# Three sublayers of a twelve-sublayer Perceiver kernel: short programs joined, small instructions moved

## The chip, the cores and the metric

The kernel runs on one core of a Trainium2 chip. The metric is device time in microseconds (us): the median of several executions. One further execution was recorded by the hardware profiler, and all rows below come from that one.

## The reference, cut to what matters

A residual stream x of 16 sequences x 64 tokens x 256 passes through twelve sublayers, each on a layer norm of x. The change touches the first (top-k cross attention over 256 context rows), the third (an attention with a gate on its heads), the fifth (a selective scan with two norms and a small network) and the first lines of the sixth (a ternary network). Cut to these:

```python
# first sublayer, 16 heads of 16
scores = where(mask, einsum('bhqd,bhkd->bhqk', qh, kh) / 4, neg)
vals, idx = top_k(scores, 64)                  # all but the 64 best go to neg
probs = softmax(full_like(scores, neg).at[..., idx].set(vals))
# third sublayer, opening
q_norm = q / norm(q, axis=-1)                  # per head
q_scaled = (q_norm + query_embedding) * softplus(temperature)
# fifth sublayer, on src = layernorm(x)
h = mamba(ln(src, n1))                         # ends in (y * silu(z)) @ out_proj_w.T
src = src + ln(h, mnorm)
f = ln(src, n2) @ ffn_w1.T
src = src + where(f >= 0, f, 0.01 * f) @ ffn_w2.T
src = src + ln(src, n3) @ fe_w.T + fe_b
x = x + src
# sixth sublayer: weights rounded to -1, 0, 1 by their mean magnitude
```

## The kernel before

The code counts sublayers from 0: the first, third, fifth and sixth are 0, 2, 4 and 5 in its names. x lies in SBUF as 8 tiles of 128 tokens x 256. Each sublayer is a chain of programs (`nc.Block`): in one, every engine has its own list of instructions, which it takes in the order written, with semaphores between engines; at its end `clear` (L80) resets the semaphores used on SP, and the next one starts behind that. `normalize` (L131) is one such program (statistics, root on ACT, reciprocal and scaling on DVE, transposes on PE, copies back on ACT); sublayers named in `FRESH` (L41) find their statistics already made. `project` (L228) and `token_product` (L2619) are two more, `softplus` (L272) a small one.

Loads: `build` (L3631) issues x, small tables, the first weights, the context (4 MB; 16.2 us from issue to landing) and the "ahead" weights on SP's queue; the first `normalize` also issues the next weights and waits for the context. `load_mask` (L816) then is a program of its own that loads the key mask and waits for it; the first projection follows it.

Sublayer 0 (`context_attention`, L930): 32 groups, each of 4 score blocks of 128x256. Per group `best_keys` (L958 on) on DVE does 8 rounds; a round finds the 8 largest of each block (MAX8, L982) and removes them (MATCH_REPLACE8, L989). In round 0 DVE waits for all four, makes a flag, the row maximum and their product (L985, L986, L993). Between groups `attend_dve` (L618) makes the softmax factor of the group four back (L653 to L655) and scales that group's product (L660). POOL adds the mask to the next group's scores (L1024) and subtracts what was left (L1035); ACT does the exponentials (L602, L610); PE also computes keys and values of later sublayers ("ahead", L868, L875).

Sublayer 2 (`layer2_ffn`, L1537): `softplus` of the temperatures, `project` of queries and keys (8 parts of 128x512, on ACT out of PSUM), then a program that squares the queries, sums per head on PE, takes the root on ACT (L1565), and on DVE the reciprocal, the product and the scaling (L1580 to L1582) for 4 parts.

Sublayer 4 (`layer4_attn`, L2951), behind the scan: gate (L2967), `token_product`, `normalize`, scale, shift and add (L2981, L2982), `normalize`, `project` to 1024 hidden columns with a leaky product on DVE (L2988), `token_product` with the rounding of the next weights beside it (`TernaryIntegers`, L2137), `normalize`, `token_product` with three additions per tile (L2997 to L3000): nine programs. Sublayer 5 then begins with a `normalize` that makes its own statistics.

## Time and profile before

| what | us |
|---|---|
| median of 3 runs | 2897.88 |
| lowest, highest | 2891.57, 2909.93 |
| the profiled execution | 2903.89 |
| its span, first to last instruction | 2901.8 |

Busy over the span: PE 71%, DVE 72%, ACT 38%, POOL 31%; the mean granted clock of PE is 0.852 of full speed (2.4 GHz; the lower level is 1.2). PE is the matmul engine, PEld its weight load, DVE the vector, ACT the scalar engine, POOL GpSimd, and SP issues DMAs and clears semaphores. A timeline row gives the start and length of an instruction (or of several merged, x4), its line, and in brackets how long the engine was idle before it and what ended that.

### The profile page before, as it was taken

To read this page: it belongs to the slowest core of one execution; us is meant where nothing else is said; L and a number is where in the kernel's file an instruction comes from. 1 tells how busy PE (TensorE), PEld (TensorE's weight loads), DVE (VectorE), ACT (ScalarE), POOL (GpSimd) and SP (SyncE) were. 2 spreads that over 40 slices of the span, in tenths; PEclk is the share of its full clock that TensorE was granted. 3 is DMA by queue.
4 is the path that set the end of the run, shared out by engine and by line. 5 is a ranking of instruction groups with operands and counts; after the bars stand their busy time and mean duration, and the time that the engine had idled before them with its cause. 6 is when DMAs were issued, how large, how long until landed. Compare 5 with 4: busy or idle time off the path is not lost. (4 is left out here: it accounts for less than half of the span.)

```text
span 2901.8 us, 40970 instructions
## 1 busy us (share of the span) xinstructions
PE 2073.4 (71%) x14436; PEld 1399.7 (48%) x14436; DVE 2076.2 (72%) x5343; ACT 1109.5 (38%) x2393; POOL 900.9 (31%) x615
## 2 busy tenths in 40 slices
PE   5567777777758487985648478888886676466668
PEld 3355555555547276851125356447785454121135
DVE  3999999999954465657983856663443345798984
ACT  2334343444323225644322446532332344433322
POOL 2222222222104020005840022054330031498960
PEclk9788888888868788997888789999996789688989
DMA  4111111111110005530000033000000200000000
GB/s 178 55 59 62 59 59 62 51 69 60 57 42 2 32 3 227 206 127 0 0 0 1 10 106 110 27 0 1 1 1 17 68 20 31 0 1 0 0 0 15
DMA packets 41763, 131.89 MB, mean 45 GB/s; under 512 B 4448, under 2 KB 10720, under 8 KB 35680
## 3 DMA queue, kind: packets, MB, share of 16 engines
q1 hardware_dynamic: 41568, 129.36, 12.1%
q8 instruction: 114, 1.87, 0.3%
q14 instruction: 81, 0.66, 0.1%
HBM read 82.16 MB, written 47.19 MB: 45 GB/s over the span
## 5 line engine op out<-in xcount | busy, mean ns | idle before, releaser
L2907 POOL TENSOR_TENSOR sub_drive<-sub_delta_u,xn_tok 128x512 f32<-128x512 f32 x192 | 403.6, 2142 | 52.4 <-ACT xn_tok L2888 52.4
L989 DVE MATCH_REPLACE8 sub_topk_work<-sub_topk_best,sub_topk_work 128x256 f32<-128x256 f32 x896 | 356.8, 411 | 0.0
L2876 PE MATMUL banks<-sub_state_out,ident 128*128 128x512 f32 x384 | 251.7, 745 | 141.7 <-DVE sub_state_out L2927 140.7
L2917 DVE TENSOR_TENSOR_SCAN sub_state<-sub_decay,sub_drive 128x512 f32<-128x512 f32 x192 | 318.9, 1663 | 19.0 <-POOL sub_drive L2907 19.0
L982 DVE MAX8 sub_topk_best<-sub_topk_work 128x8 f32<-128x256 f32 x896 | 313.1, 413 | 0.0
L1035 POOL TENSOR_TENSOR sub_probs<-sub_probs,sub_topk_work 128x1024 f32<-128x1024 f32 x32 | 75.5, 2361 | 582.7 <-ACT sub_topk_work L610 582.7
L2876 PEld LDWEIGHTS banks<-sub_state_out,ident 128*128 128x128 f32 x384 | 68.7, 217 | 298.0 <-DVE sub_state_out L2927 295.9
L2894 ACT ACTIVATE sub_decay<-sub_delta,sub_neg_a 128x504 f32 x192 | 133.4, 713 | 161.1 <-DVE sub_state L2917 161.1
L487 PE MATMUL banks<-fold,sub_own_out 128*128 128x64 f32 x64 | 21.8, 443 | 209.3 <-DVE sub_own_out L660 209.3
L868 PE MATMUL banks<-ctx_feat,weights 128*128 128x256 f32 x512 | 149.4, 445 | 11.0 <-ACT weights L909 11.0
L875 PE MATMUL banks<-weights,ctx_feat 128*128 128x512 f32 x256 | 132.4, 644 | 11.5 <-ACT weights L909 11.5
L868 PEld LDWEIGHTS banks<-ctx_feat,weights 128*128 128x128 f32 x512 | 113.7, 228 | 30.3 <-ACT weights L909 11.8
L909 ACT COPY weights<-banks 128x512 f32<-128x512 f32 x128 | 74.5, 582 | 139.9 <-PE banks L868 80.1
L2927 DVE TENSOR_TENSOR sub_state_out<-sub_state,banks 128x512 f32<-128x512 f32 x192 | 125.6, 656 | 0.0
L487 PEld LDWEIGHTS banks<-fold,sub_own_out 128*128 128x128 f32 x64 | 15.8, 307 | 227.6 <-DVE sub_own_out L660 227.6
L221 PE MATMUL banks<-ident,xn_tok 128*128 128x128 f32 x208 | 47.6, 421 | 103.0 <-DVE xn_tok L175 103.0
L250 PE MATMUL banks<-xn_feat,weights 128*128 128x512 f32 x160 | 82.9, 684 | 26.3 <-PEq L84 26.3
L2869 PE MATMUL banks<-sub_bc_split,sub_row_pick 96*128 x128 | 49.1, 478 | 64.1 <-PEq L84 58.5
L221 PEld LDWEIGHTS banks<-ident,xn_tok 128*128 128x128 f32 x208 | 41.8, 222 | 110.0 <-DVE xn_tok L175 109.6
L577 ACT ACTIVATE sub_oT<-banks,weights 128x64 f32<-128x64 f32 x32 | 10.1, 314 | 220.7 <-PE banks L487 220.7
L3285 POOL TENSOR_TENSOR weights<-weights 128x512 f32<-128x512 f32 x40 | 43.0, 1092 | 138.5 <-ACT weights L3436 110.8
L875 PEld LDWEIGHTS banks<-weights,ctx_feat 128*128 128x128 f32 x256 | 51.9, 212 | 59.8 <-issue 42.4
(554 smaller groups left out, 5150.2 us busy)
## 6 DMA issues: line engine op xcount, KB each, us to landing
kv<-weights SPq DMA_DIRECT2D x144, 256.0 KB, 2.0
sub_kv_pairs<-kv SPq DMA_DIRECT2D x32, 1024.0 KB, 5.2
kv<-weights SPq DMA_DIRECT2D x16, 512.0 KB, 2.6
sub_kv_pairs<-kv SPq DMA_DIRECT2D x16, 512.0 KB, 3.6
ctx_feat<-in_ctxT SPq DMA_DIRECT2D x1, 4096.0 KB, 16.2
sub_kv_pairs<-kv SPq DMA_DIRECT2D x16, 256.0 KB, 3.9
sub_ctx_rows<-in_ctx SPq DMA_DIRECT2D x1, 4096.0 KB, 14.3
weights<-in_w SPq DMA_DIRECT2D x1, 3771.0 KB, 20.6
```

The lines of the kernel that those rows point to most:

```text
L221: last = nc.tensor.transpose(k.banks[:, CHUNKS * h + c, t * P:(t + 1) * P], k.xn[:, 4 * h + t, c * P:(c + 1) * P], k.ident[:, :])
L250: last = nc.tensor.matmul(k.banks[0:m, n % 4, :], w[:, c, col:col + m], src[:, c, h * BANK:(h + 1) * BANK], start=(c == 0), stop=(c == chu ...
L868: last = nc.tensor.matmul(out, self.wk3[:, c, f:f + P], k.ctxT[:, c, keys], **flags)
L875: last = nc.tensor.matmul(bank, k.ctxT[:, c, part], self.wv3[:, c, n % 2 * BANK:(n % 2 + 1) * BANK], **flags)
L982: step(nc.vector.max(best[:, i, :], src[:, i, :]))
L989: step(nc.vector.match_replace(work[:, g % 2, i, :], best[:, i, :], src[:, i, :], NEG))
L1035: nc.gpsimd.tensor_tensor(a.probs[:, g % 2], a.probs[:, g % 2], work[:, g % 2], ALU.subtract).then_inc(k.sem("picked_ready"), 1)
L2876: nc.tensor.matmul(k.banks[:, c, :], k.ident[:, :], part[:, i % NP, :], start=(n == 0), stop=(n == STATES - 1)).then_inc(k.sem("parts_used ...
L2894: nc.scalar.activation(decay[:, i % NB, :].rearrange("p (b s) -> p b s", s=SEQ)[:, :, 1:], delta[:, c, cols].rearrange("p (b s) -> p b s", ...
L2907: nc.gpsimd.tensor_tensor(drive[:, i % ND, :], du[:, c, cols], brow[:, n % (AHEAD + 1), :], ALU.mult).then_inc(k.sem("drive_ready"), 1)
L2917: nc.vector.tensor_tensor_scan(state[:, i % NS, :], decay[:, i % NB, :], drive[:, i % ND, :], 0.0, ALU.mult, ALU.add).then_inc(k.sem("scan ...
L2927: nc.vector.tensor_tensor(part[:, m % NP, :], state[:, m % NS, :], c_bank(n), ALU.mult).then_inc(k.sem("parts_ready"), 1)
```

## The change

The key mask is loaded in front of "ahead" and only POOL waits for it. In sublayer 0's loop the flag, the row maximum, their product, the row sum and the factor are made by POOL; DVE keeps a reciprocal, one group earlier. In sublayer 2 the three programs of the opening become one, and root and reciprocal become a logarithm and an exponential on ACT. In sublayer 4 the nine programs become one, `inner_tail`, in two halves of four tiles; ACT takes the roots, POOL the biases and the additions to x. Its last step makes sublayer 5's statistics (`FRESH`). Helpers of `inner_tail` that are not shown do what their names say: `turn` transposes on PE, `back` returns them on ACT, `unit` is one of 16 hidden parts (128x512), `branch` one w2 tile, `normed` a reciprocal and four scalings.

```diff
-FRESH = {2, 4, 7, 8, 9, 10, 11}
+FRESH = {2, 4, 5, 7, 8, 9, 10, 11}
...
             act.wait_ge(k.sem("topk_step"), 64 * (g + 1))
+            act.wait_ge(k.sem("leftmax_ready"), g + 1)
...
+        g = s - a.out_lag + 1
+        if a.topk and 0 <= g < n:
+            dve.wait_ge(k.sem("rowsum_ready"), g + 1)
+            nc.vector.reciprocal(a.rowsum[:, g, :], a.rowsum[:, g, :]).then_inc(k.sem("inverse_ready"), 1)
         g = s - a.out_lag
         if 0 <= g < n:
             w = len(a.groups[g][4])
-            dve.wait_ge(k.sem("picked_ready" if a.topk else "exp_ready"), g + 1)
-            if a.topk:
-                link(nc.vector.tensor_tensor(a.rowsum[:, g, 0:w], a.rowsum[:, g, 0:w], a.leftsum[:, g, 0:w], ALU.subtract))
-            link(nc.vector.reciprocal(a.rowsum[:, g, 0:w], a.rowsum[:, g, 0:w]))
-            link(nc.vector.tensor_tensor(a.factor[:, g, 0:w, :], a.rowsum[:, g, 0:w].unsqueeze(2).broadcast_to([P, w, 2]),
-                                         k.hmask64[:, :].unsqueeze(1).broadcast_to([P, w, 2]), ALU.mult))
+            dve.wait_ge(k.sem("factor_ready" if a.topk else "exp_ready"), g + 1)
+            if not a.topk:
+                link(nc.vector.reciprocal(a.rowsum[:, g, 0:w], a.rowsum[:, g, 0:w]))
+                link(nc.vector.tensor_tensor(a.factor[:, g, 0:w, :], a.rowsum[:, g, 0:w].unsqueeze(2).broadcast_to([P, w, 2]),
+                                             k.hmask64[:, :].unsqueeze(1).broadcast_to([P, w, 2]), ALU.mult))
...
-def load_mask(k, mask8, name):
-    with k.nc.Block() as block:
-
-        @block.sync
-        def _(sp):
-            sp.dma_start(mask8[:, :], k.dram[name]).then_inc(k.sem("mask_loaded"), 16)
-            sp.wait_ge(k.sem("mask_loaded"), 16)
-    k.clear()
...
+            mask8 = k.key_mask
...
-                    src = work[:, g % 2] if r else sc
+                    src, eight = (work[:, g % 2], best) if r else (sc, first[:, g % 2])
+                    if r == 0 and g >= 2:
+                        dve.wait_ge(k.sem("rowmax_ready"), g - 1)
                     for i in range(4):
                         if g or r:
                             settled(3)
-                        step(nc.vector.max(best[:, i, :], src[:, i, :]))
-                    if r == 0:
-                        settled(0)
-                        nc.vector.tensor_scalar(some[:, :], best[:, :, 0], NEG, None, ALU.is_gt)
-                        nc.vector.tensor_scalar(a.rowmax[:, g, :], best[:, :, 0], -a.scale, None, ALU.mult).then_inc(k.sem("rowmax_ready"), 1)
+                        step(nc.vector.max(eight[:, i, :], src[:, i, :]))
                     for i in range(4):
                         settled(3)
-                        step(nc.vector.match_replace(work[:, g % 2, i, :], best[:, i, :], src[:, i, :], NEG))
-                    if r == 0:
-
-                        dve.wait_ge(k.sem("rowmax_ready"), g + 1)
-                        nc.vector.tensor_tensor(a.leftmax[:, g, :], a.rowmax[:, g, :], some[:, :], ALU.mult)
+                        step(nc.vector.match_replace(work[:, g % 2, i, :], eight[:, i, :], src[:, i, :], NEG))
...
+                    for s in range(len(a.groups) + 3):
...
+                        if s < len(a.groups):
+
+                            pool.wait_ge(k.sem("topk_step"), 64 * s + 4)
+                            top = first[:, s % 2, :, 0]
+                            if s:
+                                pool.wait_ge(k.sem("leftmax_ready"), s)
+                            nc.gpsimd.tensor_scalar(some[:, :], top, NEG, None, ALU.is_gt).then_inc(k.sem("some_ready"), 1)
+                            nc.gpsimd.tensor_scalar(a.rowmax[:, s, :], top, -a.scale, None, ALU.mult).then_inc(k.sem("rowmax_ready"), 1)
+                            pool.wait_ge(k.sem("some_ready"), s + 1)
+                            pool.wait_ge(k.sem("rowmax_ready"), s + 1)
+                            nc.gpsimd.tensor_tensor(a.leftmax[:, s, :], a.rowmax[:, s, :], some[:, :], ALU.mult).then_inc(k.sem("leftmax_ready"), 1)
+                        if 1 <= s <= len(a.groups):
 
                             g = s - 1
                             pool.wait_ge(k.sem("left_ready"), g + 1)
                             nc.gpsimd.tensor_tensor(a.probs[:, g % 2], a.probs[:, g % 2], work[:, g % 2],
                                                     ALU.subtract).then_inc(k.sem("picked_ready"), 1)
+                            nc.gpsimd.tensor_tensor(a.rowsum[:, g, :], a.rowsum[:, g, :], a.leftsum[:, g, :], ALU.subtract).then_inc(k.sem("rowsum_ready"), 1)
+                        if s >= 3:
+
+                            g = s - 3
+                            pool.wait_ge(k.sem("inverse_ready"), g + 1)
+                            nc.gpsimd.tensor_tensor(a.factor[:, g, :, :], k.hmask64[:, :].unsqueeze(1).broadcast_to([P, 4, 2]),
+                                                    a.rowsum[:, g, :].unsqueeze(2).broadcast_to([P, 4, 2]), ALU.mult).then_inc(k.sem("factor_ready"), 1)
...
-        softplus(k, [(w["temp"], heat[:, 0, :], heat[:, 1, :])])
...
-        project(k, [(w[n], c * P, o[:, c, :], w[bn][:, c:c + 1], ACT.Identity)
-                    for n, bn, o in (("wq", "bq", qT), ("wk", "bk", kT)) for c in range(CHUNKS)])
...
+                for m in range(n_parts):
+                    part(m, "wq", m, "query_ready")
+                part(0, "wk", n_parts, "key_ready")
+                for m, (c, h) in enumerate(parts):
+                    pe.wait_ge(k.sem("squares_ready"), m + 1)
+                    nc.tensor.matmul(k.banks[:, m, :], w["same16"], sq[:, c, cols(h)], start=True, stop=True).then_inc(k.sem("norm_in_psum"), 1)
+                    if m + 1 < n_parts:
+                        part(m + 1, "wk", n_parts + m + 1, "key_ready")
...
+                for m, (c, h) in enumerate(parts):
+                    act.wait_ge(k.sem("query_ready"), m + 1)
+                    nc.scalar.activation(qT[:, c, cols(h)], k.banks[:, m, :], ACT.Identity, bias=w["bq"][:, c:c + 1]).then_inc(k.sem("query_out"), 1)
+                    nc.scalar.activation(sq[:, c, cols(h)], k.banks[:, m, :], ACT.Square, bias=w["bq"][:, c:c + 1]).then_inc(k.sem("squares_ready"), 1)
+                act.wait_ge(k.sem("heat_low"), 1)
+                nc.scalar.activation(e, e, ACT.Ln, bias=1.0).then_inc(k.sem("heat_log"), 1)
+                for m, (c, h) in enumerate(parts):
+                    act.wait_ge(k.sem("norm_in_psum"), m + 1)
+                    nc.scalar.activation(sq[:, c, cols(h)], k.banks[:, m, :], ACT.Ln).then_inc(k.sem("norm_log"), 1)
+                for m, (c, h) in enumerate(parts):
+                    act.wait_ge(k.sem("norm_log"), m + 1)
+                    nc.scalar.activation(sq[:, c, cols(h)], sq[:, c, cols(h)], ACT.Exp, scale=-0.5).then_inc(k.sem("norm_inverse"), 1)
...
+                for m, (c, h) in enumerate(parts):
+                    dve.wait_ge(k.sem("key_ready"), m + 1)
+                    last = nc.vector.tensor_scalar(kT[:, c, cols(h)], k.banks[:, n_parts + m, :], w["bk"][:, c:c + 1], None, ALU.add)
+                dve.wait_ge(k.sem("heat_log"), 1)
+                link(nc.vector.tensor_tensor(low, low, e, ALU.add))
+                link(nc.vector.scalar_tensor_tensor(w["temp"], w["temp"], 0.0, low, ALU.max, ALU.add))
+                for m, (c, h) in enumerate(parts):
+                    dve.wait_ge(k.sem("norm_inverse"), m + 1)
+                    link(nc.vector.tensor_tensor(qT[:, c, cols(h)], qT[:, c, cols(h)], sq[:, c, cols(h)], ALU.mult))
+                    nc.vector.tensor_scalar(qT[:, c, cols(h)], qT[:, c, cols(h)], w["qe"][:, c:c + 1], w["temp"][:, c:c + 1], ALU.add, ALU.mult)
...
+            gated_product(0)
+            gated_product(1)
+            turn(1, 0, 4)
+            for n in range(7):
+                unit(n)
+            turn(1, 1, 6)
+            for n in range(7, 2 * nh):
+                unit(n)
+                if n == 9:
+                    pe.wait_ge(k.sem("norm1_back"), 4)
+                    ints.pe(pe)
+            for t in range(6):
+                branch(t)
+            pe.wait_ge(k.sem("hidden_copied"), 2 * nh)
+            turn(2, 0, 0)
+            branch(6)
+            end(0)
+            branch(7)
+            pe.wait_ge(k.sem("norm2_back"), 2)
+            turn(2, 1, 0)
+            end(1)
...
+            root(0, 0)
+            root(1, 0)
+            back(1, 0, 4, w["n2g"], w["n2b"])
+            root(0, 1)
+            for n in range(5):
+                copy(n)
+            root(1, 1)
+            copy(5)
+            copy(6)
+            back(1, 1, 6, w["n2g"], w["n2b"])
+            copy(7)
+            act.wait_ge(k.sem("gated_ready"), 2)
+            ints.act(act)
+            for n in range(8, 2 * nh):
+                copy(n)
+            root(2, 0)
+            back(2, 0, 0, w["n3g"], w["n3b"])
+            root(2, 1)
+            back(2, 1, 0, w["n3g"], w["n3b"])
+
+        @block.gpsimd
+        def _(pool):
+            pool.wait_ge(k.sem("gated_ready"), 2)
+            for h in range(2):
+                nc.gpsimd.tensor_tensor(s[:, 4 * h:4 * h + 4, :], s[:, 4 * h:4 * h + 4, :], w["mb"].unsqueeze(1).broadcast_to([P, 4, D]),
+                                        ALU.add).then_inc(k.sem("s_biased"), 1)
+            pool.wait_ge(k.sem("norm1_turned"), 2)
+            nc.gpsimd.tensor_tensor(k.x[:, :, :], k.x[:, :, :], w["feb"].unsqueeze(1).broadcast_to([P, TILES, D]), ALU.add).then_inc(k.sem("x_biased"), 1)
+            pool.wait_ge(k.sem("x_biased"), 1)
+            for t in range(TILES):
+                pool.wait_ge(k.sem("branch_added"), t + 1)
+                nc.gpsimd.tensor_tensor(k.x[:, t, :], k.x[:, t, :], s[:, t, :], ALU.add).then_inc(k.sem("stream_added"), 1)
...
+            def stream(h):
+
+                inverse(0, h)
+                dve.wait_ge(k.sem("s_biased"), h + 1)
+                for t in half(h):
+                    last = nc.vector.scalar_tensor_tensor(k.xn[:, t, :], product(t), mv[:, 0, t, 0:1], w["mg"], ALU.subtract, ALU.mult)
+                link(last)
+                for t in half(h):
+                    last = nc.vector.scalar_tensor_tensor(s[:, t, :], k.xn[:, t, :], rate[:, 0, t:t + 1], s[:, t, :], ALU.mult, ALU.add)
+                link(last)
+                for t in half(h):
+                    last = nc.vector.bn_stats(stat[:, 1, t, :], s[:, t, :])
+                link(last)
+                variance(1, h)
...
+            def end(t):
+                dve.wait_ge(k.sem("end_ready"), t + 1)
+                dve.wait_ge(k.sem("stream_added"), t + 1)
+                nc.vector.tensor_tensor(k.x[:, t, :], k.x[:, t, :], k.banks[:, 4 + t % 2, 0:D], ALU.add).then_inc(k.sem("end_added"), 1)
+                dve.wait_ge(k.sem("end_added"), t + 1)
+                nc.vector.bn_stats(k.stats[:, t, :], k.x[:, t, :])
+
+            for h in range(2):
+                cols = slice(h * BANK, (h + 1) * BANK)
+                nc.vector.tensor_tensor(u[:, :, cols], u[:, :, cols], z[:, :, cols], ALU.mult).then_inc(k.sem("gated_ready"), 1)
+            product_stats(0)
+            product_stats(1)
+            variance(0, 0)
+            stream(0)
+            product_stats(2)
+            normed(1, 0)
+            product_stats(3)
+            variance(0, 1)
+            stream(1)
+            dve.wait_ge(k.sem("norm1_turned"), 1)
+            normed(1, 1)
+            for n in range(10):
+                leaky(n)
+            ints.scales(dve, link)
+            for n in range(10, 2 * nh):
+                leaky(n)
+            for t in range(4):
+                branch(t)
+                if t < 3:
+                    ints.dve(dve, link, t)
+            variance(2, 0)
+            branch(4)
+            dve.wait_ge(k.sem("norm1_turned"), 2)
+            normed(2, 0)
+            ints.dve(dve, link, 3)
+            branch(5)
+            ints.dve(dve, link, 4)
+            branch(6)
+            for t in half(0):
+                end(t)
+            ints.dve(dve, link, 5)
+            branch(7)
+            variance(2, 1)
+            normed(2, 1)
+            for t in half(1):
+                end(t)
...
+        k.mask_loaded = ctx.enter_context(nc.semaphore("key_mask_loaded"))
+        entry = ExitStack()
+        k.key_mask = k.sb(entry, "key_mask", [P, BATCH * CTX], U8)
...
                 sp.dma_start(k.ctxT[:, :, :], dram["ctxT"].rearrange("(c p) n -> p c n", p=P)).then_inc(rest, 16)
+                sp.dma_start(k.key_mask[:, :], dram["mask_xattn"]).then_inc(k.mask_loaded, 16)
                 n = dram["ahead"].shape[1]
                 sp.dma_start(k.weights[1][:, AHEAD_AT:AHEAD_AT + n], dram["ahead"]).then_inc(k.ahead_loaded, 16)
```

## Rows read from the trace of the kernel before

**Rows 1.** Windows by stage: start:end, length, busy PE, PEld, DVE, ACT, POOL, clock, DMA
```profile
51.10:827.70 776.60, 547.12 (x2228) 406.86 (x2226) 772.38 (x3293) 305.42 (x814) 192.47 (x128) 0.83 0.16 60
...
967.00:1012.30 45.30, 21.55 (x40) 9.02 (x40) 18.58 (x15) 14.35 (x20) 0.20 (x1) 0.75 0.00 0
...
1492.20:1617.70 125.50, 85.48 (x290) 59.65 (x290) 64.58 (x154) 21.86 (x35) 0.00 (x0) 0.81 0.00 1
```

**Rows 2.** DMA issues: target<-source, queue, count, KB each, us from issue to landing
```profile
sub_key_mask<-in_mask_xattn SPq DMA_DIRECT2D x1, 512.0 KB, 9.0
```

**Rows 3.** Timeline, start: start us, length us, engine, line, operation, count, [idle before <-releaser]
```profile
20.94 0.33 SPq L821 DMA_DIRECT2D sub_key_mask<-in_mask_xattn  x1
...
30.67 1.19 PE L250 MATMUL banks<-xn_feat,weights 128*128 128x512 f32 x1 [14.96 <-PEq L84]
```

**Rows 4.** Timeline of DVE, one boundary between two groups of the top-k loop
```profile
412.68 0.16 DVE L653 TENSOR_TENSOR sub_rowsum<-sub_rowsum,sub_left_sum 128x4 f32<-128x4 f32 x1
...
413.49 1.39 DVE L982 MAX8 sub_topk_best<-sub_masked_scores 128x8 f32<-128x256 f32 x4
...
416.72 1.40 DVE L982 MAX8 sub_topk_best<-sub_topk_work 128x8 f32<-128x256 f32 x4
...
419.60 0.74 DVE L982 MAX8 sub_topk_best<-sub_topk_work 128x8 f32<-128x256 f32 x2
```

**Rows 5.** Timeline of POOL and DVE, the group after that
```profile
433.36 2.34 POOL L1024 TENSOR_TENSOR sub_masked_scores<-sub_masked_scores,sub_key_low 128x1024 f32<-128x1024 f32 x1
...
437.69 0.42 DVE L982 MAX8 sub_topk_best<-sub_masked_scores 128x8 f32<-128x256 f32 x1
```

**Rows 6.** Timeline, the third sublayer's opening
```profile
965.58 0.69 DVE L184 COPY xn_feat<-banks 128x512 f32<-128x512 f32 x1 [1.50 <-PE banks L221]
...
968.80 1.28 ACT L288 ACT_TABLE_LOAD   x1
...
969.07 0.20 POOL L294 TENSOR_TENSOR sub_heat<-sub_heat 128x2 f32<-128x2 f32 x1 [27.25 <-DVE sub_heat L300]
...
971.57 16.35 PE L250 MATMUL banks<-xn_feat,weights 128*128 128x512 f32 x32 [6.02 <-PEq L84]
...
975.35 0.69 ACT L260 ACTIVATE sub_qT<-banks,weights 128x512 f32<-128x512 f32 x1 [5.05 <-PE banks L250]
...
993.22 3.35 DVE L1580 RECIPROCAL sub_q_squares<-sub_q_squares 128x512 f32<-128x512 f32 x1 [22.53 <-ACT sub_q_squares L1565]
...
996.60 0.69 DVE L1581 TENSOR_TENSOR sub_qT<-sub_qT,sub_q_squares 128x512 f32<-128x512 f32 x1
...
1011.03 0.55 DVE L1582 TENSOR_SCALAR sub_qT<-sub_qT,weights 128x512 f32<-128x512 f32 x1
```

**Rows 7.** Timeline, the end of the first sublayer and the program behind it
```profile
834.10 2.34 POOL L1035 TENSOR_TENSOR sub_probs<-sub_probs,sub_topk_work 128x1024 f32<-128x1024 f32 x1 [15.59 <-ACT sub_topk_work L610]
...
834.92 1.54 DVE L653 TENSOR_TENSOR sub_rowsum<-sub_rowsum,sub_left_sum 128x4 f32<-128x4 f32 x1
...
854.46 1.41 DVE L151 BATCH_NORM_STATS2 ln_stats<-x_tok 128x6 f32<-128x256 f32 x4 [2.93 <-PEq L84]
```

**Rows 8.** Timeline of DVE and ACT, the fifth sublayer's tail and the sixth's opening
```profile
1492.24 2.29 DVE L2967 TENSOR_TENSOR sub_u<-sub_u,sub_z 128x2048 f32<-128x2048 f32 x1 [1.10 <-PEq L84]
...
1534.40 0.60 ACT L260 ACTIVATE sub_leaky_hidden<-banks 128x512 f32<-128x512 f32 x1 [4.59 <-PE banks L250]
...
1561.11 0.60 ACT L260 ACTIVATE sub_leaky_hidden<-banks 128x512 f32<-128x512 f32 x1 [1.12 <-PE banks L250]
...
1571.96 0.42 DVE L2991 TENSOR_TENSOR sub_inner_stream<-sub_inner_stream,banks 128x256 f32<-128x256 f32 x1 [3.05 <-PE banks L2630]
...
1575.43 0.42 DVE L2991 TENSOR_TENSOR sub_inner_stream<-sub_inner_stream,banks 128x256 f32<-128x256 f32 x1 [3.04 <-PE banks L2630]
...
1616.57 0.42 DVE L3000 TENSOR_TENSOR x_tok<-x_tok,sub_inner_stream 128x256 f32<-128x256 f32 x1
...
1617.69 1.41 DVE L151 BATCH_NORM_STATS2 ln_stats<-x_tok 128x6 f32<-128x256 f32 x4 [0.70 <-PEq L84]
```

225 lines of the change are left out of this document (157 added, 68 removed).

## The prediction

> **What bounds the kernel now.** I first read the page's busy shares: no engine is full over the span, so each sublayer has its own limit and the change must be priced stage by stage. Next came the windows by stage [rows 1]. In sublayer 0's top-k loop DVE is busy for 772.38 of 776.60 us: DVE's instruction list is the time there, and only what leaves DVE counts. In the third sublayer's opening DVE works 18.58 and PE 21.55 of 45.30 us, and in the fifth sublayer's tail PE 85.48 and DVE 64.58 of 125.50: these are chains of short programs in which the engines take turns. Then I read the DMA issues and the timeline at the start. The key mask is issued at 20.94 and takes 9.0 us to land [rows 2], so it lands at 29.9, and the first projection starts at 30.67 after 14.96 us of idle PE [rows 3]: the mask's program holds everything back. Last came the timelines of the loop, the opening and the tail, for the terms below.
>
> **Sublayer 0, the mask.** The load moves ahead of "ahead" on SP's queue and the program that waits for it goes. The program in front still waits for the context, which stays in front of the mask in the queue; so the projection can start near 21.0, where the mask is issued today, instead of 30.67: 9.6 us. Only POOL waits for the mask now, in front of its first group, some 16 us later. "ahead" and the next weights, behind the mask, shift by the 0.5 MB that the mask itself moves. If the mask shared bandwidth with the context instead of queueing behind it, it would cost up to 2.0 us (0.5 MB at the context's 4 MB in 16.2 us), so 7.6 to 9.7.
>
> **Sublayer 0, the loop.** Round 0 of a group lasts 3.23 us (413.49 to 416.72) and an ordinary round 2.88 (416.72 to 419.60) [rows 4]. The wait for the best eight and three small instructions are the difference; with them on POOL round 0 should be an ordinary one: 0.35 us x 32 groups = 11.2. Between two groups four small instructions take 0.81 us (412.68 to 413.49), 0.20 each because each waits for the one before. Two remain, and the reciprocal no longer has a waiter right behind it on DVE: 0.21 for the product and between 0 and 0.20 for the reciprocal; I take 0.10, as for an instruction that is followed at once. That saves 0.50 on 29 groups (three run after the loop's last round): 14.5. What must hide the moved work is POOL: its mask addition ends at 433.36 + 2.34 = 435.70 and DVE needs it at 437.69 [rows 5], 1.99 us of slack in the tightest kind of group. Two of the moved instructions (row sum, factor) run in front of that addition; a small one on POOL takes 0.20 [rows 6], so about 0.5 with their waits, and the shorter period takes 0.85 more: 0.6 is left, and DVE stays full. Behind the last group I charge 1.6 us: POOL's last subtraction (834.10, 2.34 us) now stands in front of a factor that DVE used to make for itself while it ran [rows 7], and PE's fold and transposes queue behind that; the bounds are 0 and 2.6. Five more semaphores to clear: the gap behind this program, with some thirty, is 2.93 us [rows 7], behind one with three 0.70 [rows 8], so 0.08 each at most; I take 0.3. Net 23.8; bounds 18 (POOL's slack used up in every other group) and 29 (all of both differences).
>
> **The third sublayer's opening.** Today normalizing ends at 966.27, the projection starts at 971.57 behind the small temperature program, its first part is out 3.78 us later, and the last of four groups of reciprocal, product and scaling ends at 1011.58 [rows 6]. Afterwards PE starts about 0.9 behind normalizing, at 967.2. A part costs 3.8 us, then an estimated 2.5 (between its neighbours), then 1.78 (the mean of the tail's 16 like parts, 1534.40 to 1561.11 [rows 8]): the four query parts are out by 977.1, the first key part at 978.8. From there a norm product (half of the columns, 0.89) and a key part alternate, and the fourth norm is out at 987.7. ACT's two readings of a part (0.69 each) fit into PE's 1.78 and its logarithms follow PE; the last ends at 988.4. A table load of 1.28 and 0.6 for the first exponential bring 990.3. DVE's copies of the keys are done by then, and four times 0.69 + 0.55 end at 995.3. The reciprocals, four of 3.35 us, are gone from the path. That is 16.3 us; nine more semaphores cost 0.5: 15.8. Bounds: 13 (0.3 us for each of some ten hand-overs that I gave nothing) and 18.
>
> The table load is where a stated rule and a row part. The row shows a load of its own in front of the logarithm, directly behind an exponential [rows 6], so I charge one in each direction. The Trainium skill, "ScalarE: Activation LUTs", section on table sets, says that one set holds exponential and logarithm and that a logarithm and an exponential behind it need a single load; by that this part would save 17.1 instead of 15.8 and the sum would be 79.7 instead of 78.4. The case's row speaks for two sets; the order logarithm, then exponential is not in it.
>
> **The fifth sublayer's tail.** Today it runs from 1492.24 to 1616.99, 124.75 us [rows 8]. The new chain, in us from its start: the first half of the gate 1.2 (half of 2.29), four product tiles (half a part each: two slow ones of 1.9, two of 0.89) 6.8, statistics, aggregates, root and reciprocal 8.9, twelve DVE instructions of 128x256 at about 0.36 (four of this size take 1.41) and an aggregate 13.8, then the other pair's statistics, four normalizing ones, transposes and ACT's return 18.5. Half 1 follows on DVE while PE is in the 16 hidden parts: the first two 3.8 and 2.5, the next five 1.78 each to 33.7, the second turn 1.0, three more parts to 40.0, a stop until ACT has the two weight sums (an estimated 4.1 us, at most eight times the 0.60 of 512 columns, started behind the eighth copy) at 41.6, six parts to 52.3. The DVE part of these is shorter than PE's. Each w2 tile takes 3.47 (1571.96 to 1575.43): six to 73.1, a turn 1.0, the seventh tile 77.6, four end tiles at 0.9 81.2, the eighth tile 84.7. Behind it stand in a row: addition, statistics, aggregate, root, reciprocal, normalizing, transposes and return, 0.8 + 1.2 + 2.2 + 1.4, 90.3; four end tiles, the first two slow, with DVE's last addition 96.5. This saves 28.2; 26 more semaphores cost at most 2.1, I take 1.5: 26.7. The half of each normalization that is hidden lies under PE's parts; if in-order queues undo that cover twice (5 us a time), and hand-overs take 3 more, the saving is 14; with every wait hidden PE's own 85.5 us of today [rows 1] would remain, which saves 37 net.
>
> **The sixth sublayer's opening.** Its eight statistics go into the tail's end, where they are priced: two groups of 1.41 [rows 8] less the root they partly hid: 2.5 (1.4 to 2.8).
>
> **Sum.** 9.6 + 23.8 + 15.8 + 26.7 + 2.5 = 78.4. The profiled execution took 2903.89 us (span 2901.8 and 2.1 around it), so it becomes 2825.5; it lies 6.0 above the median of the runs, 2897.88, from which 2819.5 follows.
>
> **Rivals.** (a) POOL's work blocks DVE in the tail. For it: the row sum that takes 0.16 us [rows 4] took 1.54 beside POOL's subtraction and ended with it [rows 7]. The tail gets about 14 us of such POOL work (six times the 2.34 of 1024 elements), beside DVE's leaky, stream and rounding instructions. If all of it lands on the path: 2833. Against it: the largest piece lies beside the leaky products, which wait for PE. The Trainium skill, "GPSIMD Engine Reference", Specifications, states this sharing for DVE instructions with two SBUF inputs or in a two-port mode; by that rule the trace's row is the regular case and the time is the 2833 of this paragraph at worst. (b) The joined tail leaves PE at the lower of its two clock levels, 1.2 GHz, in the hidden parts and w2 tiles: 16 x 1.78 + 8 x 3.47 = 56 us more, 2876. Against it: the granted clock in the tail is 0.81 with all its gaps [rows 1], and the gaps go. (c) The mask is not what held the projection: 2829. Against it: the landing at 29.9. (d) Slower than before: POOL paces the top-k loop. Its chain in front of the next group's mask addition is in order, so any excess over the 2.0 - 0.85 us of slack is paid in each tight group, which is every other one. At 10 us for the moved work that is 8.85 x 16 = 142, so 2961; it decides against the change from 78.4 / 16 + 1.15 = 6 us, some twelve times the 0.5 that I count.
>
> **Chances.** The forecast case 0.80, (a) 0.11, (b) 0.03, (c) 0.04, (d) 0.02. The smallest sum of the bounds is 7.6 + 18 + 13 + 14 + 1.4 = 54.0, the largest 9.7 + 29 + 18 + 37 + 2.8 = 96.5: 2801 to 2844; the runs scatter by some 10 us around their median, so the range is 2798 to 2846, and it holds (a) and (c). A measurement of this kernel tells about 1%, 29 us, from no change. Faster by over 1%: 0.95, all but (b) and (d). Within 1%: (b), 0.03. Slower: 0.02.
>
> **What would show it.** Right: the projection at 21; round 0 as long as the others and about 0.3 us between groups; DVE without idle time in the loop, now some 750 us long; the first inverse exponential about 24 us behind normalizing; a tail of 95 to 100 us with PE's parts and tiles back to back. Wrong: DVE idle in front of a group's first MAX8 (d); rounding or leaky instructions drawn out beside POOL (a); hidden parts of 3.5 us (b); ACT's root or return waiting behind copies in the tail, which would cost more than I gave.

## The result, and the profile after

Measured: 2820.76 us (median of 4 executions, 2812.80 to 2822.24), against 2903.90 for the kernel before (now 4 executions, 2891.57 to 2909.93). The ratio is 0.9713, 95% interval 0.9672 to 0.9755; forecast were 2819.5 us and faster by over 1%. The profiled execution took 2822.24 us (span 2820.4); for it the sum had given 2825.5.

So close a total proves little, since errors can cancel. The test is the span cut at the same events in both profiles:

| stretch | before | after | gain | forecast |
|---|---|---|---|---|
| start to the first projection | 30.67 | 20.27 | 10.4 | 9.6 |
| from there to the second sublayer | 823.74 | 799.53 | 24.2 | 23.8 |
| second sublayer (not edited) | 105.21 | 98.46 | 6.8 | 0 |
| third: normalizing's end to the attention | 46.06 | 28.92 | 17.1 | 15.8 |
| from there to the fifth's tail (not edited) | 479.91 | 483.02 | -3.1 | 0 |
| fifth's tail, to the sixth's first program | 125.41 | 98.07 | 27.3 | 26.7 |
| sixth: to its first reading of the normalized tiles | 7.77 | 4.86 | 2.9 | 2.5 |
| from there to the end (not edited) | 1276.38 | 1280.62 | -4.2 | 0 |

The third's normalization, left out, is 6.65 in both. The edited stretches gained 82.0 where 78.4 was forecast; those without an edit moved by 6.8, -3.1 and -4.2, together -0.6. Each forecast term is right to within 1.3 us (to within 1.8 against a second profile of the changed kernel, shown below, in which the tail took 100.51). That the total is right too needs the second fact: three changes that nothing in the forecast explains happen to cancel.

The windows of the changed kernel that answer to [rows 1] (top-k loop, third sublayer's opening, fifth's tail; same columns):

```profile
41.31:792.60 751.29, 551.10 (x2228) 410.42 (x2226) 751.07 (x3143) 305.13 (x814) 223.17 (x284) 0.84 0.17 62
924.91:953.83 28.92, 19.34 (x40) 8.31 (x40) 8.08 (x15) 13.98 (x22) 0.19 (x2) 0.85 0.01 4
1436.85:1534.92 98.07, 81.10 (x290) 55.78 (x290) 60.22 (x143) 21.08 (x35) 15.67 (x11) 0.91 0.00 1
```

In the loop DVE is busy for 751.07 of 751.29 us: still its list and nothing else. The opening's DVE work is 8.08 us, without four reciprocals. In the tail PE is busy for 81.10 of 98.07 us, where it was 85.48 of 125.50: the engines' turns have become overlap, and the mean granted clock is 0.91 instead of 0.81.

The timeline rows of the changed kernel that answer to [rows 2 to 8] (start, length, engine, line, operation, idle time before):

```profile
4.23 0.47 SPq L3933 DMA_DIRECT2D key_mask<-in_mask_xattn  x1
...
20.27 2.04 PE L250 MATMUL banks<-xn_feat,weights 128*128 128x512 f32 x2 [5.19 <-PEq L84]
...
391.56 0.19 DVE L652 RECIPROCAL sub_rowsum<-sub_rowsum 128x4 f32<-128x4 f32 x1
391.65 0.28 DVE L664 TENSOR_TENSOR sub_own_out<-banks,sub_own_factor 128x128 f32<-128x128 f32 x1
391.83 1.42 DVE L978 MAX8 sub_topk_first<-sub_masked_scores 128x8 f32<-128x256 f32 x4
...
394.71 1.41 DVE L978 MAX8 sub_topk_best<-sub_topk_work 128x8 f32<-128x256 f32 x4
...
411.42 2.35 POOL L1014 TENSOR_TENSOR sub_masked_scores<-sub_masked_scores,sub_key_low 128x1024 f32<-128x1024 f32 x1
...
415.13 1.10 DVE L978 MAX8 sub_topk_first<-sub_masked_scores 128x8 f32<-128x256 f32 x3
...
798.14 2.34 POOL L1036 TENSOR_TENSOR sub_probs<-sub_probs,sub_topk_work 128x1024 f32<-128x1024 f32 x1 [15.10 <-ACT sub_topk_work L611]
800.44 0.20 POOL L1038 TENSOR_TENSOR sub_rowsum<-sub_rowsum,sub_left_sum 128x4 f32<-128x4 f32 x1
...
819.84 1.41 DVE L151 BATCH_NORM_STATS2 ln_stats<-x_tok 128x6 f32<-128x256 f32 x4 [3.22 <-PEq L84]
...
924.22 0.69 DVE L184 COPY xn_feat<-banks 128x512 f32<-128x512 f32 x1 [1.51 <-PE banks L221]
...
925.72 10.76 PE L1574 MATMUL banks<-xn_feat,weights 128*128 128x512 f32 x20 [1.54 <-PEq L84]
...
945.72 1.28 ACT L1604 ACT_TABLE_LOAD   x1
947.01 1.15 ACT L1604 ACTIVATE sub_q_squares<-sub_q_squares 128x512 f32<-128x512 f32 x2
...
952.03 0.55 DVE L1626 TENSOR_SCALAR sub_qT<-sub_qT,weights 128x512 f32<-128x512 f32 x1
...
1436.85 1.23 DVE L3223 TENSOR_TENSOR sub_u<-sub_u,sub_z 128x1024 f32<-128x1024 f32 x1 [1.10 <-PEq L84]
...
1455.84 2.08 PE L3059 MATMUL banks<-xn_feat,weights 128*128 128x512 f32 x2 [1.54 <-ACT xn_feat L3118]
...
1487.41 1.90 PE L3070 MATMUL banks<-weights,sub_leaky_hidden 128*128 128x256 f32 x8
...
1525.19 1.22 PE L3080 MATMUL banks<-weights,xn_feat 128*128 128x256 f32 x2 [1.54 <-ACT xn_feat L3118]
...
1531.95 0.43 DVE L3219 BATCH_NORM_STATS2 ln_stats<-x_tok 128x6 f32<-128x256 f32 x1
...
1534.96 0.45 DVE L154 BATCH_NORM_AGGREGATE ln_meanvar<-ln_stats 128x2 f32<-128x6 f32 x5 [2.59 <-PEq L84]
```

The mask is issued at 4.23 and PE projects at 20.27 [rows 2, 3]. Round 0 lasts 2.88 us (391.83 to 394.71) as the others do, and 0.27 lies between two groups (391.56 to 391.83) [rows 4]. POOL's mask addition ends at 413.77, 1.36 us ahead of the MAX8 that needs it [rows 5]; in the tightest group of this profile it is 0.96 (556.71 to 557.67). Behind the loop the row sum stands behind POOL's last subtraction [rows 7]. In the opening the first exponential starts 22.1 us behind normalizing (924.91 to 947.01), after a table load of its own; the last scaling ends at 952.58 [rows 6]. In the tail PE begins the hidden parts 19.0 us after the gate, the w2 tiles 50.6 after it, the last end tiles 88.3 after it, and DVE ends at 95.5 [rows 8].

### The profile page after: what moved, and what is told of

It reads as the page before. It is cut to its first block and busy times, and to the rows that moved or that the text cites. A ratio compares the mean times of both kernels' runs of the same rounds, so it can differ in the third digit from the quotient of the medians.

```text
span 2820.4 us, 40890 instructions
## 1 busy us (share of the span) xinstructions
PE 2068.9 (73%) x14436; PEld 1397.3 (50%) x14436; DVE 2033.8 (72%) x5163; ACT 1106.3 (39%) x2393; POOL 948.2 (34%) x786
## 5 line engine op out<-in xcount | busy, mean ns | idle before, releaser
L487 PEld LDWEIGHTS banks<-fold,sub_own_out 128*128 128x128 f32 x64 | 15.8, 307 | 200.9 <-DVE sub_own_out L664 200.9
L221 PE MATMUL banks<-ident,xn_tok 128*128 128x128 f32 x176 | 40.1, 421 | 75.4 <-DVE xn_tok L175 75.4
L981 DVE MATCH_VALUE_LOAD sub_topk_work<-sub_topk_best,sub_topk_work 128x8 f32 x896 | 79.7, 89 | 0.0
L1014 POOL TENSOR_TENSOR sub_masked_scores<-sub_masked_scores,sub_key_low 128x1024 f32<-128x1024 f32 x32 | 75.1, 2348 | 6.0 <-ACT sub_masked_scores L594 4.8
```

What stands on the lines that cost most here:

```text
L981: step(nc.vector.match_replace(work[:, g % 2, i, :], eight[:, i, :], src[:, i, :], NEG))
L1014: nc.gpsimd.tensor_tensor(sc, sc, low[:, b, :].unsqueeze(1).broadcast_to([P, 4, CTX]), ALU.add).then_inc(k.sem("masked_ready"), 1)
```

## The experiments

All start from the changed kernel. Two readings are given of each: the median, and the length of the edited stretch in the profile.

**The changed kernel once more**, with no edit.

> The changed kernel once more, nothing edited. In its first profile the second sublayer, whose code the change does not touch, lasted 98.46 us at a mean granted clock of 0.86, against 105.21 us at 0.78 before; the eleventh and twelfth lasted 6.5 us longer than before. Theory: such differences come with the execution; the first, third and fifth sublayers repeat within 1 us, the second may come anywhere from 98 to 106, the total is 2813 to 2830. Rival: they belong to the change, by what runs ahead of those stages; then the second sublayer is again 98 to 99 us and the last two again 590 us together.

Measured: 2824.49 us (2822.09 to 2825.11), ratio 0.9727 (0.9692 to 0.9761). The opening is 28.92 again, the first sublayer (from one weight load to the next) 810.85 after 810.30, the tail 100.51 after 98.07. The second sublayer took 100.50; the last three 119.22 + 470.73 = 589.95, after 119.28 + 470.78. So the theory holds for the second sublayer, and the rival for the end: there the profile repeats to 0.1 us. The tail's 2.4 us are more than the 1 us that the theory allowed the edited sublayers. More on this below.

**The mask's program back.**

```diff
+            with nc.Block() as block:
+
+                @block.sync
+                def _(sp):
+                    sp.dma_start(mask8[:, :], k.dram["mask_xattn"]).then_inc(k.mask_loaded, 16)
+                    sp.wait_ge(k.mask_loaded, 16)
...
-                sp.dma_start(k.key_mask[:, :], dram["mask_xattn"]).then_inc(k.mask_loaded, 16)
```

> The key mask again in a program of its own behind the first normalization, all else as changed. Theory: the first projection starts near 30.5 us instead of 20.27, so the kernel loses 9.6 to 10.4 us and nothing else moves. Rival (c) of the prediction, the mask was not what held the projection: the projection still starts at 21 us, loss 0.

The timeline of this kernel's start:

```profile
20.21 0.33 SPq L954 DMA_DIRECT2D key_mask<-in_mask_xattn  x1
...
29.63 2.05 PE L250 MATMUL banks<-xn_feat,weights 128*128 128x512 f32 x2 [14.74 <-PEq L950]
```

The projection starts at 29.63 instead of 20.27, 9.36 later: rival (c) is dead. Yet the median, 2827.10 (2825.92 to 2830.22), is only 2.6 us above that of the run without an edit, 2824.49, with which all medians of this section are compared. The missing 7 us are in stretches without an edit. Profile against profile, the second, third, fifth and tenth sublayers and the last two are 16.0 us shorter together (the last two 465.95 instead of 470.73), and the fourth, seventh and eighth 8.2 longer (the seventh 156.26 instead of 151.25).

**The five small instructions of the loop back on DVE** (that part of the diff reversed).

> The five small instructions of the top-k loop back on DVE, all else as changed. Theory: DVE's list is the loop's time, so the loop goes from 751 back to 776 us and the first sublayer gains 24 us (23.8 in the prediction). Rival: part of the 25 us came from the earlier start or from the clock (PE shares the loop); then the loop comes back to less than 770 us.

The window of this kernel's loop, first MAX8 to the product behind the last round (columns as in [rows 1]):

```profile
40.53:818.47 777.94, 547.18 (x2228) 407.15 (x2226) 773.36 (x3296) 305.17 (x814) 192.35 (x128) 0.84 0.16 60
```

777.94 us instead of 751.29, and the first sublayer 834.88 instead of 810.85: 24.0, as forecast. PE is busy for 547 us in one and 551 in the other and its clock is 0.84 in both, so the clock had no share. The median, 2844.60, is 20.1 above: the last two sublayers took 465.94 once more.

**The third sublayer's opening back to three programs** (that part of the diff reversed).

> The third sublayer's opening as three programs with root and reciprocal, all else as changed. Theory: the stretch from the end of normalizing to the first instruction of the attention goes from 28.9 us back to 45.3 or more, a loss of 15.8 (prediction) to 17.1 us (profiles). Rival: a part of the gain was the granted clock, 0.75 before and 0.86 after in this stretch; then the loss is 12 us or less.

From normalizing to the attention 46.68 us instead of 28.92: 17.8, no less than the profiles had shown. The rival is out: the projection starts at the lower clock in both (a granted clock of 0.50 while its first part takes 3.79 us). The median is 2832.66, 8.2 above; the third sublayer as a whole lost 13.7, the rest of it having taken 4.1 less, and the last two sublayers took 465.98.

**The fifth sublayer's nine programs back, the sixth making its own statistics** (those parts of the diff reversed).

> The fifth sublayer's tail as nine programs again, the sixth sublayer making its own statistics, all else as changed. Theory: fifth and sixth sublayer together lose the 26.7 + 2.5 = 29.2 us of the prediction or up to the 32 that the two profiles show from the tail's first instruction to the end of the sixth sublayer. Rival: part of that was the clock (0.81 in the tail before, 0.93 after); then PE's hidden parts and w2 tiles at the same clock leave a loss of 22 us or less.

From the gate to the sixth sublayer's first reading 133.30 us; in the changed kernel 102.93 in its first profile and 105.37 in the second: 28 to 30 us. PE is busy for 85.58 us in this tail at a clock of 0.81, 4.5 more than in the changed one's first profile (0.91): at most so much of the gain is PE's own time on a higher clock, the rest is overlap. The median is 2849.39, 24.9 above.

The four losses by stretch are 9.4 + 24.0 + 17.8 + 27.9 (second profile) = 79.1; by medians 2.6 + 20.1 + 8.2 + 24.9 = 55.8. Whoever had the medians alone would say that the parts overlap and that the mask is worth 2.6 us. Against the changed kernel's first four executions (2820.76) the same medians give 6.3 + 23.8 + 11.9 + 28.6 = 70.7: the sum of medians hangs on which series it is taken from.

**The joined opening with root and reciprocal**: what joining alone is worth.

```diff
-                    ...(sq[:, c, cols(h)], k.banks[:, m, :], ACT.Ln)...
...
-                    ...(sq[:, c, cols(h)], sq[:, c, cols(h)], ACT.Exp, scale=-0.5)...
+                    ...(sq[:, c, cols(h)], k.banks[:, m, :], ACT.Sqrt)...
...
+                    link(nc.vector.reciprocal(sq[:, c, cols(h)], sq[:, c, cols(h)]))
```

> The third sublayer's opening stays one program, but each norm is a root on ACT and a reciprocal of 3.35 us on DVE again. Theory: the four reciprocals start behind DVE's last key copy, 0.3 us before the present end of the logarithms, and 4 x (3.35 + 0.73 + 0.46) = 18.2 us follow, so the opening ends 11 us later; of the 17.1 us of this part the joining is worth 6 and logarithm and exponential 11. Rival: joining alone does it, the reciprocals hide beside PE's key parts: 0 to 3 us later.

DVE's timeline in this opening:

```profile
944.69 0.75 DVE L1616 TENSOR_SCALAR sub_kT_all<-banks,weights 128x512 f32<-128x512 f32 x1 [1.82 <-PE banks L1574]
...
945.74 3.35 DVE L1622 RECIPROCAL sub_q_squares<-sub_q_squares 128x512 f32<-128x512 f32 x1
949.13 0.69 DVE L1623 TENSOR_TENSOR sub_qT<-sub_qT,sub_q_squares 128x512 f32<-128x512 f32 x1
949.86 0.55 DVE L1624 TENSOR_SCALAR sub_qT<-sub_qT,weights 128x512 f32<-128x512 f32 x1
950.32 3.34 DVE L1622 RECIPROCAL sub_q_squares<-sub_q_squares 128x512 f32<-128x512 f32 x1
...
963.56 0.55 DVE L1624 TENSOR_SCALAR sub_qT<-sub_qT,weights 128x512 f32<-128x512 f32 x1
```

Behind the last key copy come four times 3.35 + 0.69 + 0.55, and the attention starts 39.97 us behind normalizing: 11.05 later, as expected. Of this part's 17.1 us joining is worth 6.1 and the logarithm 11.0. Median 2829.79.

**All four norm products ahead of the last key parts.**

```diff
-                    if m + 1 < n_parts:
-                        part(m + 1, "wk", n_parts + m + 1, "key_ready")
+                for m in range(1, n_parts):
+                    part(m, "wk", n_parts + m, "key_ready")
```

> In the joined opening PE makes all four norm products before the last three key parts instead of between them. Theory: ACT's logarithms wait for PE (1.88 to 1.98 us idle before each of the last three), so they end near 941 instead of 945.7, and with DVE's key copies then last (near 944) the opening ends 3 to 4.5 us earlier. Rival: the key parts bound the end (DVE scales behind the last key copy): 1 us or less.

Its timeline, as far as it shows the new order:

```profile
929.47 8.82 PE L1574 MATMUL banks<-xn_feat,weights 128*128 128x512 f32 x20 [1.54 <-PEq L84]
...
938.13 1.45 PE L1583 MATMUL banks<-sub_q_squares,weights 128*128 128x512 f32 x3
...
942.38 1.28 ACT L1604 ACT_TABLE_LOAD   x1
...
946.91 0.75 DVE L1619 TENSOR_SCALAR sub_kT_all<-banks,weights 128x512 f32<-128x512 f32 x1 [0.97 <-PE banks L1574]
...
952.24 0.55 DVE L1626 TENSOR_SCALAR sub_qT<-sub_qT,weights 128x512 f32<-128x512 f32 x1
```

ACT's logarithms no longer wait between PE's key parts, and the table load behind them starts 13.7 us after normalizing (928.66 to 942.38) instead of 20.8 (924.91 to 945.72). DVE's last key copy sets the end now. The attention starts 25.38 us behind normalizing instead of 28.92, within the 3 to 4.5 us that were expected, but only in part for the reason given. PE's first 20 matmuls, which no edit touches, take 8.82 us here and 10.76 in the changed kernel (925.72): the granted clock over the first part of the projection is 1.00 here and 0.50 there, in both profiles. Two other runs, with the opening as changed, had this start as well, "own statistics" and "loop undone"; PE's first row in the former:

```profile
927.32 8.82 PE L1574 MATMUL banks<-xn_feat,weights 128*128 128x512 f32 x20 [1.54 <-PEq L84]
```

Their openings took 26.98 us. So 1.9 of the 3.5 us are the clock, and the new order is worth 1.6. Median 2822.71 (2815.29 to 2824.92), which shows nothing: the second sublayer took 101.90 in its profile.

**The weight sums at the tail's start.**

```diff
+            act.wait_ge(k.sem("gated_ready"), 2)
+            ints.act(act)
             root(0, 0)
...
-            act.wait_ge(k.sem("gated_ready"), 2)
-            ints.act(act)
             for n in range(8, 2 * nh):
```

> ACT takes the two weight sums of 128x2048 at the tail's start, where it is idle for 7 us, instead of behind the eighth copy. Theory: PE's stop of 1.2 us before the small product of the sums goes, so the tail gets 1.0 to 1.5 us shorter. Rival: PE catches up nothing because the w2 tiles wait for something else: 0. Other rival: the sums delay ACT's first root, 1 to 4 us longer.

From the first hidden part to the first w2 tile 31.80 us, where the changed kernel has 31.57 in one profile and 33.14 in the other. PE's stop is gone, but its start on the lower clock moves this stretch by as much. Counted from PE's second turn, behind that start, the stretch to the first w2 tile is 16.64 us (1473.63 to 1490.27) where both profiles of the changed kernel have 18.05 (1469.36 to 1487.41 in the first): 1.4 gained, as expected. Median 2826.32 (2820.68 to 2829.47).

**Both.**

> Both improvements: in the third sublayer all four norm products before the last key parts, in the fifth sublayer ACT's two weight sums at the tail's start. Theory: 3.5 us less in the opening (25.4 us from normalizing to the attention) and 1 to 2 less in the tail, so 4.5 to 5.5 us in these stages; in the total only if the stages without edits keep their clock, otherwise anything from 0 to 10 us less than the changed kernel. Rival: the stages give it back and the total is that of the changed kernel, ratio 0.9725.

PE's timeline around the small product of the weight sums, first in the changed kernel's second profile, then with both edits:

```profile
1474.76 5.40 PE L3059 MATMUL banks<-xn_feat,weights 128*128 128x512 f32 x12
1481.35 0.35 PE L2204 MATMUL banks<-weights 128*128 128x2 f32 x2 [1.18 <-ACT sub_z L2199]
```

```profile
1474.46 0.28 PE L2204 MATMUL banks<-weights 128*128 128x2 f32 x2
1474.60 10.55 PE L3059 MATMUL banks<-xn_feat,weights 128*128 128x512 f32 x24
```

The 1.18 us of waiting for ACT are gone; 30.52 us from the first hidden part to the first w2 tile (16.63 from the second turn), the attention of the third sublayer again 25.38 us behind normalizing, the tail 97.25. Median 2818.19 (2813.47 to 2822.34, 5 executions), ratio 0.9714 (0.9693 to 0.9735), against 2824.49 and 0.9727 (0.9692 to 0.9761): better by 1.6 us of order in the opening (PE's first 20 matmuls took 8.82 us again) and by 1.4 in the tail, not separable by the total.

**Forty more small POOL instructions per group of the loop.**

```diff
+                        if 1 <= s < len(a.groups) - 1:
+                            for i in range(40):
+                                nc.gpsimd.tensor_tensor(spare[:, i, :], a.leftmax[:, s - 1, :], a.leftmax[:, s - 1, :], ALU.subtract)
```

> Forty more small POOL subtractions (0.15 us each behind one another, 6.0 us) in every group of the top-k loop, in front of the next group's mask addition, their results unused. In the changed kernel's profile the addition ends 1.36 us before DVE's first MAX8 in one group and 4.3 us before it in the next, by turns. Theory, rival (d)'s mechanism: the excess over this slack is paid, 4.6 us in each of 15 tight groups and 1.7 in each of 15 loose ones, so the loop goes from 751 to about 845 us and DVE idles in front of each group; that is enough to lose all that the change gained. Rival: the addition can slip further back without cost (it is two groups ahead); 0 to 10 us. Other rival: the prediction's own slack, 0.6 us and tight groups alone: 81 us.

The timeline of a tight group, and the view of DVE's waits (us in total, times, longest):

```profile
441.66 0.26 DVE L664 TENSOR_TENSOR sub_own_out<-banks,sub_own_factor 128x128 f32<-128x128 f32 x1
446.53 0.75 DVE L979 MAX8 sub_topk_first<-sub_masked_scores 128x8 f32<-128x256 f32 x2 [4.61 <-POOL sub_masked_scores L1015]
...
444.15 2.34 POOL L1015 TENSOR_TENSOR sub_masked_scores<-sub_masked_scores,sub_key_low 128x1024 f32<-128x1024 f32 x1
```

```profile
DVE sub_topk_first L979 <- POOL sub_masked_scores L1015: 81.9, 15, 25.5
```

DVE idles for 4.61 us in front of MAX8, the expected 4.6, and the mask addition releases it. Such waits come 14 times, in all 81.9 less the 25.5 of the loop's start (which the changed kernel has too): 56.4. The loose groups pay nothing, but for 1.1 us in one: POOL's subtraction starts 13.4 us ahead of their first MAX8 instead of 9.3 (405.12 to 418.54, in the changed kernel 382.53 to 391.83), since the group before was late for DVE and not for POOL. The loop grew by 67.4 (751.02 to 818.41) where 94 was expected, and the first sublayer by 66.9; what is left is another thing that the line view shows, of the changed kernel and then of this one (count, ns at least, median, most):

```profile
L804 DVE TENSOR_TENSOR x_tok<-sub_branch,x_tok x8: 424/461/1299, 250.5 to 816.2; 128x256 f32<-128x256 f32 x8
```

```profile
L804 DVE TENSOR_TENSOR x_tok<-sub_branch,x_tok x8: 424/2634/2654, 258.7 to 883.3; 128x256 f32<-128x256 f32 x8
```

The addition of the branch to x, two SBUF inputs on DVE, is drawn out to 2.63 us and more in five of its eight executions, which all start within POOL's 128x512 products of the query heads (L678): 9.7 us by the group's busy time (13.6 against 3.9). In the changed kernel it meets their end at most and takes up to 1.30. The loop's MAX8 and MATCH_REPLACE8, with one large input, stay at 0.41. Median 2890.13, ratio 0.9966 (0.9954 to 0.9979): 6 us of POOL work take back 66 of the 76 us by which the changed kernel is faster, nearly what rival (d) had. The prediction left 0.6 us of slack in the tightest group, where 0.96 is measured, and mostly 1.0 to 2.1 in the others of its kind; so its 81 us were too dear, and so was the 94 of this run's theory, which charged the loose groups too.

**The tail without POOL's addition of the last bias to x**, which is missing from the result.

```diff
-            nc.gpsimd.tensor_tensor(k.x[:, :, :], k.x[:, :, :], w["feb"]...).then_inc(k.sem("x_biased"), 1)
-            pool.wait_ge(k.sem("x_biased"), 1)
```

> POOL's one addition of the last bias to x (128x2048) is left out of the fifth sublayer's tail, and so that bias is missing from the result. In the changed kernel's profiles it takes 5.92 us, and the leaky instructions beside it 1.06 us instead of 0.69. Theory: the leaky instructions are back at 0.69, which takes 3 us of DVE's work away, and the tail is as long as it was (95.5 to 98 us), since PE sets the end. Rival (a) of the prediction: the 3 us were on the path and the tail gets 2 to 3 us shorter, below 94 us.

DVE's leaky instructions in the changed kernel (second profile; with POOL's addition), then without the addition:

```profile
1472.95 8.52 DVE L3206 SCALAR_TENSOR_TENSOR sub_leaky_hidden<-sub_leaky_hidden 128x512 f32<-128x512 f32 x8
1481.71 1.29 DVE L3206 SCALAR_TENSOR_TENSOR sub_leaky_hidden<-sub_leaky_hidden 128x512 f32<-128x512 f32 x2 [0.23 <-ACT sub_leaky_hidden L3124]
...
1475.01 5.92 POOL L3153 TENSOR_TENSOR x_tok<-x_tok,weights 128x2048 f32<-128x2048 f32 x1 [28.58 <-PE banks L3049]
```

```profile
1470.72 5.03 DVE L3204 SCALAR_TENSOR_TENSOR sub_leaky_hidden<-sub_leaky_hidden 128x512 f32<-128x512 f32 x8
1479.47 0.69 DVE L3204 SCALAR_TENSOR_TENSOR sub_leaky_hidden<-sub_leaky_hidden 128x512 f32<-128x512 f32 x1 [3.71 <-ACT sub_leaky_hidden L3124]
```

Eight leaky instructions take 8.52 us beside POOL's 5.92 and 5.03 without it: 3.5 us of contention, as rival (a) feared. All of it falls on one instruction, the eighth: it starts at 1477.30, takes 4.17 us and ends 0.5 behind POOL's addition, while three that start beside that addition before it keep 0.69. But the next one then waits 3.71 us for ACT instead of 0.23: 3.5 given back to the last tenth. The tail took 100.45 after 100.51. Median 2825.62. Contention is there and costs nothing, because PE sets the pace.

**The sixth sublayer's own statistics back**, the joined tail as changed.

```diff
-FRESH = {2, 4, 5, 7, 8, 9, 10, 11}
+FRESH = {2, 4, 7, 8, 9, 10, 11}
...
-                dve.wait_ge(k.sem("end_added"), t + 1)
-                nc.vector.bn_stats(k.stats[:, t, :], k.x[:, t, :])
```

> The joined tail stays, but its end makes no statistics for the sixth sublayer, which makes its own again. Theory: from the start of the tail to the sixth sublayer's first reading of the normalized tiles it takes 2.0 to 2.8 us more than the 103 to 105.6 of the changed kernel (2.5 in the prediction: two groups of 1.41 behind the tail less what the eight small ones cost inside). Rival: the statistics cost as much in the tail as they save behind it: 0.5 us or less.

The sixth sublayer's opening is 7.77 us instead of 4.86, a loss of 2.9; from the gate it is 105.82, against 102.93 and 105.37 in the changed kernel's profiles, since the tail alone varies by 2.4 us with the clock. The opening is settled, the net sum not. Median 2821.39, below the changed kernel's second: the edit loses 2.9 us and the total gains 3.1, the last two sublayers having taken 466.06 and the third's opening 26.98.

## Why the prediction was right

**The mask.** The mechanism and the size held: 9.36 us when it alone is undone. The 10.4 between the two profiles is above the bound of 9.7, mostly because in the changed kernel's execution everything began earlier: its first statistics started at 6.97, the earlier kernel's at 7.51, which leaves 9.9.

**The loop.** From the first MAX8 to the last MATCH_REPLACE8 it went from 776.64 (51.12 to 827.76) to 751.02 us (41.31 to 792.33): 25.62, forecast 11.2 + 14.5 = 25.7. The end lost 0.8 instead of 1.6 + 0.3 (26.70 to 27.51 from the last MATCH_REPLACE8 to the next sublayer's first statistics), and 0.6 were lost ahead of the first MAX8, which the working left out. DVE stays full because POOL's mask addition ends 0.96 us early or more in every group behind the first; the dose shows that this slack is the margin.

**The opening.** Mis-sized by 1.3 to 2.0 us, the largest miss. The term that was mis-sized is the second part of the projection, estimated at 2.5 us: the copies at 929.51 and 931.37 are 1.86 apart (2.30 before, 975.35 to 977.65), and the two parts behind it take 1.72 each instead of 1.78, so the four query parts were out 0.9 us earlier than forecast. The chain behind them was 0.4 shorter than forecast. How much depends on the clock at the start: where the projection started at full clock, the opening took 26.98 us, 1.9 less still. Joining and logarithm were not told apart in the prediction; the run with the root gives them 6.1 and 11.0.

**The table load.** A row of the trace [rows 6] stood against a stated rule. The Trainium skill, "ScalarE: Activation LUTs", section on table sets, has one set with exponential and logarithm, so that no load lies between the two. Here a load of 1.28 us stands between the last logarithm and the first exponential (945.72): the measurement decides. The 17.1 us measured for this part equal what the rule would have given, but by accident: the load is there, and the difference to 15.8 was made mostly by the projection, as just said.

**The tail.** The chain held at each of its points, in us from the gate, forecast and measured: hidden parts 18.5 and 19.0, w2 tiles 52.3 and 50.6, last end tiles 90.3 and 88.3, end 96.5 and 95.5. Of the 2.0 us that it was ahead, 1.0 went in the last end tiles, which take 7.2 instead of 6.2. The gap for 26 more semaphores: from 0.70 to 2.58 us, 1.9 where 1.5 was taken. In the second profile the tail took 2.4 us more.

**Rivals.** (a) Its contention is real (3.5 us) and hidden. The Trainium skill, "GPSIMD Engine Reference", Specifications, names DVE instructions with two SBUF inputs as those that contend with POOL. The trace agrees in both places: the leaky instruction (up to 4.17 us instead of 0.69) and the addition to x (2.63) are drawn out, MAX8 at 0.41 is not. (b) didn't come: the hidden parts and w2 tiles ran at the durations that the prediction took from the tail of before (a w2 tile 3.46 us). (c) is refuted by the run, (d) by DVE's 0.2 us of idle time, and its mechanism confirmed by the dose.

**What was right by luck.** The forecast held all other stretches at zero. They moved by up to 6.8 us, and the total is right because they cancel. The forecast also started from 2897.88, the median of three executions; with the fourth the kernel before stands at 2903.90, so by medians the change took off 83.1 us where 78.4 was forecast, and that the medians agree within 1.3 us is luck too.

## What to carry to other kernels

Sum a change of many parts stage by stage and test it stage by stage: undo one part, and read the length of its own stretch between two fixed events, not the total. A total can hide more than half of a part's worth (it showed 8.2 of 17.8 us here, and 2.6 of 9.4) when stretches downstream change their length. The stretch itself needs a look too: compare the same matmuls in both profiles first, since a start at another clock can pass for the effect of an edit (1.9 of 3.5 us, above). Moving small instructions from a full engine to another is paid by the slack of the other engine's next deadline; measure that slack in every group and take the tightest, as end of the helper to start of the user.
